# Attention and mixture-of-experts block: the opening's weights, rope tables and second rope rearranged

**Trace summary.** One profiled execution on the slowest core, in us unless ns is written; L12 is line 12 of the kernel. 1 busy time (PEld: TensorE's weight loads), 2 busy tenths in 40 slices (PEclk: granted clock), 3 DMA queues, 4 the chain that ended last, 5 costly groups with the idle time before them and its releaser, 6 DMA issues.

```text
span 712.3 us, 15500 instructions
## 1 busy us (share of the span) xinstructions
PE 624.3 (88%) x4412; PEld 582.4 (82%) x4412; DVE 564.4 (79%) x1920; ACT 568.4 (80%) x2186; POOL 565.5 (79%) x599
## 2 busy tenths in 40 slices
PE   2667999999999999999999999998668789999970
PEld 2446999989998998998999889997557689999860
DVE  6799988888998988888898899999455575555476
ACT  5869999999989999999998999998655256666543
POOL 5889889999999999999999989998853324665565
PEclk9879999999999999999999999999899899999995
DMA  8012499742000000000000000003222243443253
GB/s 335 1 30 98 152 334 334 196 4 43 2 2 1 2 1 2 1 2 1 1 2 1 2 0 3 1 24 105 106 82 70 96 120 105 120 130 120 79 218 118
DMA packets 50834, 54.20 MB, mean 76 GB/s; under 512 B 19808, under 2 KB 42336, under 8 KB 50624
## 3 DMA queue, kind: packets, MB, share of 16 engines
q1 hardware_dynamic: 47344, 43.84, 21.1%
q0 software_dynamic: 3408, 9.38, 3.6%
HBM read 23.76 MB, written 29.51 MB: 75 GB/s over the span
## 4 chain that ended last, share of the span: by engine, by line
POOL 46%; PE 27%; DVE 13%; issue 7%; ACT 5%; DMA 1%; another core or an unknown queue 0%; SPq 0%; POOLq 0%; ACTq 0%; DVEq 0%
POOL ropes L1717 10%; POOL ropes L1709 10%; POOL ropes L1712 8%; POOL rs L1698 8%; PE pQ L456 3%; PE pQ L458 2%; PE pQ L457 2%; POOL hrow L1731 2%; PE pO L456 2%; POOL osb L1738 2%; POOL lr L1698 2%; PE pO L457 2%; PE pO L458 1%; PE pS L456 1%; PE pA L725 1%
## 5 line engine op out<-in xcount | busy, mean ns | idle before, releaser
L456 PE MATMUL pQ<-W 128*128 128x512 f32 (+2 forms) x334 | 118.5, 355 | 10.8 <-DVE ropes L1216 6.6
L872 ACT ACTIVATE P<-P,nmx 128x128 f32<-128x128 f32 (+1 forms) x256 | 118.7, 490 | 0.6 <-DVE nmx L1237 0.6
L457 PE MATMUL pQ<-W 128*128 128x512 f32 (+2 forms) x334 | 114.4, 342 | 0.0
L458 PE MATMUL pQ<-W 128*128 128x512 f32 (+2 forms) x334 | 114.0, 341 | 0.0
L1709 POOL TENSOR_TENSOR ropes<-ropes 128x640 f32<-128x640 f32 x64 | 100.5, 1570 | 12.9 <-DVE ropes L1216 12.9
L880 ACT ACTIVATE P<-P,rinv 128x128 f32<-128x128 f32 (+1 forms) x256 | 105.7, 480 | 3.7 <-DVE rinv L1243 3.5
L456 PE MATMUL pO<-W 128*128 128x256 f32 (+1 forms) x323 | 95.4, 295 | 13.0 <-issue 5.7
L1717 POOL TENSOR_TENSOR ropes<-ropes 128x640 f32<-128x640 f32 x64 | 102.2, 1596 | 5.0
L1247 DVE TENSOR_TENSOR W<-pP,W 128x384 fp32r<-128x384 f32 x128 | 70.4, 550 | 39.6 <-ACT W L885 38.2
L457 PE MATMUL pO<-W 128*128 128x256 f32 (+1 forms) x323 | 91.9, 284 | 0.0
L857 ACT ACTIVATE ropes<-pQ 128x128 f32<-128x128 f32 x320 | 88.2, 298 | 4.2 <-POOL ropes L1717 4.2
(11 more groups left out here) (237 smaller groups left out, 2212.2 us busy)
## 6 DMA issues: line engine op xcount, KB each, us to landing
xs<-stage SPq DMA_DIRECT2D x1, 17550.0 KB, 58.3
stage<-xs SPq DMA_DIRECT2D x39, 130.0 KB
ropes<-in_ew SPq DMA_DIRECT2D x8, 608.0 KB
stage<-in_wqkv SPq DMA_DIRECT2D x3, 768.0 KB, 8.1
stage<-ys SPq DMA_DIRECT2D x4, 512.0 KB, 5.7
ropes<-ys SPq DMA_DIRECT2D x4, 512.0 KB, 8.5
out<-X SPq DMA_DIRECT2D x8, 256.0 KB, 2.0
X<-in_wo SPq DMA_DIRECT2D x1, 1536.0 KB, 12.5
```

The source lines that it names most:

```text
L456: e.matmul(out, lh, rh, start=start, stop=False, skip_group_check=True)
L457: e.matmul(out, lh, rl, start=False, stop=False, skip_group_check=True)
L458: return e.matmul(out, ll, rh, start=False, stop=stop, skip_group_check=True)
L872: a = e.activation(P[:, z, span(t)], P[:, z, span(t)], ACT.Exp, bias=nmx[:, z, t:t + 1], scale=-1.0, accum_out=sums[:, z, t:t + 1])
```

**Timings so far.**

| what | value |
|---|---|
| median of 3 executions | 714.28 us (714.21 to 715.12) |
| the profiled execution | 714.55 us, its span 712.3 us |
| busy: PE, PEld, DVE, ACT, POOL | 88%, 82%, 79%, 80%, 79% |
| chain of waits that ended last | POOL 46%, PE 27%, DVE 13%, issue 7%, ACT 5% |
| POOL's three rope lines L1717, L1709, L1712 and the root L1698 in that chain | 10%, 10%, 8%, 8% |
| busy tenths in 40 slices of 17.8 us, the first ten: PE | 2 6 6 7 9 9 9 9 9 9 |
| the same, DVE | 6 7 9 9 9 8 8 8 8 9 |
| the same, ACT | 5 8 6 9 9 9 9 9 9 9 |
| the same, POOL | 5 8 8 9 8 8 9 9 9 9 |
| granted TensorE clock, tenths of full speed, the same slices | 9 8 7 9 9 9 9 9 9 9 |

**Computes.**

```python
x = x + layernorm(attn(layernorm(x), ...))            # x: (8, 256, 256)
x = x + layernorm(ffn(layernorm(x), ...))

def attn(x, w_qkv, w_o, qn_g, qn_b, kn_g, kn_b):      # H, HKV, D = 16, 4, 128
    qkv = einsum('bsh,oh->bso', x, w_qkv)
    q, k, v = split(qkv, ...)                         # 16 q heads, 4 k heads, 4 v heads
    q = layernorm(q) * qn_g + qn_b
    k = layernorm(k) * kn_g + kn_b
    q = q * cos + rotate_half(q) * sin
    k = k * cos + rotate_half(k) * sin
    w = softmax(mask(q k^T / sqrt(D)))                # causal, k and v shared by 4 q heads
    return einsum('bsd,od->bso', (w v), w_o)
```

**Change tried.** The table work changes hands: GpSimd now makes the tables of tile 0 and VectorE those of tile 1. The scaling of the gains by 1/sqrt(D) goes from GpSimd to ScalarE, the mean of the first group's second weight half from ScalarE to VectorE. For the unit u = 1 GpSimd computes only the root; the add, the scaling and the addition of TB are done on VectorE, in `rope_end(1)` at step 4. The second group's weights are centred at step 2 and split at step 4 instead of before step 0 and at steps 1 and 2. Groups 2 and 3 are prepared one to two steps later, the output weights are split at steps 11 to 18 instead of 5 to 12, and the constants of the router at step 19 instead of 16.

```diff
-MEAN = {(2, 0): 2, (2, 1): 3, (3, 0): 6, (3, 1): 7}
-CENTRE = {(2, 0): 4, (2, 1): 4, (3, 0): 8, (3, 1): 8}
-HI = {(2, 0): 4, (2, 1): 5, (3, 0): 8, (3, 1): 9}
-LO = {(2, 0): 5, (2, 1): 6, (3, 0): 9, (3, 1): 10}
-WOS = [5, 6, 7, 8, 9, 10, 11, 12]
-ZERO = 16
+MEAN = {(2, 0): 4, (2, 1): 5, (3, 0): 7, (3, 1): 8}
+CENTRE = {(2, 0): 6, (2, 1): 6, (3, 0): 9, (3, 1): 9}
+HI = {(2, 0): 6, (2, 1): 7, (3, 0): 9, (3, 1): 10}
+LO = {(2, 0): 7, (2, 1): 7, (3, 0): 10, (3, 1): 11}
+WOS = [11, 12, 13, 14, 15, 16, 17, 18]
+ZERO = 19
...
 # ScalarE
-            wq_mean(0, 1)
             wq_hi(0, 0)
+            ln1_hi(0)
+            e.wait_ge(s_dtab, 32)
+            e.activation(gb[:, 2:4, :], gb[:, 2:4, :], ACT.Copy, scale=float(D) ** -0.5).then_inc(s_gain, 1)
             wq_hi(0, 1)
-            ln1_hi(0)
             wq_mean(1, 0)
-            wq_mean(1, 1)
             spread(0, "A")
             spread(0, "C")
             for s in range(STEPS):
...
-                if s == 1:
+                if s == 2:
+                    wq_mean(1, 1)
+                    spread(1, "A")
+                    spread(1, "C")
+                if s == 4:
                     spread(0, "B")
                     wq_hi(1, 0)
                     wq_hi(1, 1)
-                if s == 2:
-                    spread(1, "A")
-                    spread(1, "C")
                     spread(1, "B")
...
 # VectorE
+            def rope_end(u):
+
+                z, z3 = u % 2, u % 3
+                v3 = t1[:, z3, :].rearrange("p (h d) -> p h d", h=5)
+                e.wait_ge(s_t2, 2 * u + 2)
+                e.tensor_tensor(t1[:, z3, :], t1[:, z3, :], t2[:, z, :], ALU.add).then_inc(s_tabB_d, 1)
+                e.wait_ge(s_tabB_d, 2)
+                e.wait_ge(s_rs, u + 1)
+                e.tensor_tensor(v3, v3, rs[:, z, :].unsqueeze(2).to_broadcast([128, 5, D]),
+                                ALU.mult).then_inc(s_tabB_d, 1)
+                e.wait_ge(s_tabB_d, 3)
+                e.wait_ge(s_spread, 6)
+                e.wait_ge(s_rope, u)
+                e.tensor_tensor(v3, v3, TB[:, u % 2, :, :], ALU.add).then_inc(s_rope, 1)
...
             ln1_stats(0)
-            wq_mean00()
+            wq_mean0(0)
             wq_centre(0, 0)
             ln1_apply(0)
+            wq_mean0(1)
             wq_centre(0, 1)
             ln1_lo(0)
             wq_lo(0, 1)
-            table0("A")
-            table0("C")
-            wq_centre(1, 0)
-            wq_centre(1, 1)
-            table0("B")
+            table1("A")
+            table1("C")
             for s in range(STEPS):
...
-                if s in (1, 2):
-                    wq_lo(1, s - 1)
+                if s == 2:
+                    wq_centre(1, 0)
+                    table1("B")
+                    wq_centre(1, 1)
+                if s == 4:
+                    wq_lo(1, 0)
+                    wq_lo(1, 1)
+                    rope_end(1)
...
 # GpSimd, rope(u)
                 root(5, ss[:, z, :], rs[:, z, :], 1.0 / D, (s_sq, 2 * u + 2), s_qvar, s_rs, u)
+                if u == 1:
+                    return
...
-                if u < 2:
-                    e.wait_ge(s_spread, (3, 6)[t])
+                if u == 0:
+                    e.wait_ge(s_spread, 5)
                 e.tensor_tensor(v3, v3, TB[:, t, :, :], ALU.add).then_inc(s_rope, 1)
...
 # GpSimd, before step 0
-            e.wait_ge(s_dtab, 32)
-            e.tensor_scalar(gb[:, 2:4, :], gb[:, 2:4, :], float(D) ** -0.5, None, ALU.mult).then_inc(s_gain, 1)
             e.wait_ge(s_wqhi, 1)
             e.tensor_tensor(WQ[:, 0, 1, 0, :], raw_q[0][:, 0, :], f(WQ[:, 0, 0, 0, :]),
                             ALU.subtract).then_inc(s_wqlo_p, 1)
             e.wait_ge(s_gain, 1)
-            put(TA[:, 1, :, :], cs[:, 0, 1, :], 0, False).then_inc(s_tab_p, 1)
-            put(TC[:, 1, :, :], cs[:, 1, 1, :], 0, True).then_inc(s_tab_p, 1)
+            put(TA[:, 0, :, :], cs[:, 0, 0, :], 0, False).then_inc(s_tab_p, 1)
+            put(TC[:, 0, :, :], cs[:, 1, 0, :], 0, True).then_inc(s_tab_p, 1)
...
```

More of the change, by code:

```diff
@@ L832, in spread @@
                 if t == 0:
+                    e.wait_ge(s_tab_p, "ACB".index(which) + 1)
+                else:
                     e.wait_ge(s_tab_d, "ACB".index(which) + 1)
-                else:
-                    e.wait_ge(s_tab_p, "ACB".index(which) + 1)
                 e.activation(dst[:, 2:5, :], dst[:, 1:2, :].to_broadcast([128, 3, D]), ACT.Copy).then_inc(s_spread, 1)
@@ L1159, in ln1_lo, with wq_mean0 @@
                                 f(hT[:, b % 2, 0, :, :]), ALU.subtract).then_inc(s_hT, 1)
[L1161 to L1164, removed]
+            def wq_mean0(kk):
+                m = wmean[:, 0, 5 * kk:5 * kk + 5]
+                e.wait_ge(s_dwq[kk], 16)
+                e.tensor_reduce(m, raw_q[0][:, kk, 0:QKW].rearrange("p (h d) -> p h d", h=5), AXX,
                                 ALU.add).then_inc(s_wsum, 1)
-                e.wait_ge(s_wsum, 1)
+                e.wait_ge(s_wsum, kk + 1)
                 e.tensor_scalar(m, m, 1.0 / D, None, ALU.mult).then_inc(s_wmean_d, 1)
@@ L1170, in wq_centre @@
                 qk = raw_q[g][:, kk, 0:QKW].rearrange("p (h d) -> p h d", h=5)
-                if (g, kk) == (0, 0):
-                    e.wait_ge(s_wmean_d, 1)
+                if g == 0:
+                    e.wait_ge(s_wmean_d, kk + 1)
                 else:
-                    e.wait_ge(s_wmean_a, 2 * g + kk)
+                    e.wait_ge(s_wmean_a, 2 * g + kk - 1)
                 e.tensor_tensor(qk, qk, wmean[:, g, 5 * kk:5 * kk + 5].unsqueeze(2).to_broadcast([128, 5, D]),
@@ L1189, in put, with table1 @@
                 return a
-            def table0(which):
-                dst = TAB[which][:, 0, :, :]
+            def table1(which):
+                dst = TAB[which][:, 1, :, :]
                 if which == "A":
                     e.wait_ge(s_gain, 1)
-                    put(dst, cs[:, 0, 0, :], 0, False).then_inc(s_tab_d, 1)
+                    put(dst, cs[:, 0, 1, :], 0, False).then_inc(s_tab_d, 1)
                 elif which == "C":
-                    put(dst, cs[:, 1, 0, :], 0, True).then_inc(s_tab_d, 1)
+                    put(dst, cs[:, 1, 1, :], 0, True).then_inc(s_tab_d, 1)
                 else:
-                    put(dst, cs[:, 0, 0, :], 1, False)
-                    put(ctmp[:, 0, :, :], cs[:, 1, 0, :], 1, True).then_inc(s_tabB_d, 1)
+                    put(dst, cs[:, 0, 1, :], 1, False)
+                    put(ctmp[:, 1, :, :], cs[:, 1, 1, :], 1, True).then_inc(s_tabB_d, 1)
                     e.wait_ge(s_tabB_d, 1)
-                    e.tensor_tensor(dst[:, 0:2, :], dst[:, 0:2, :], ctmp[:, 0, :, :], ALU.add).then_inc(s_tab_d, 1)
+                    e.tensor_tensor(dst[:, 0:2, :], dst[:, 0:2, :], ctmp[:, 1, :, :], ALU.add).then_inc(s_tab_d, 1)
+            def rope_end(u):
[11 more added lines that the diff above has]
+                e.tensor_tensor(v3, v3, TB[:, u % 2, :, :], ALU.add).then_inc(s_rope, 1)
             def rope(u, y):
@@ L1209, in rope @@
                 if u < 2:
-                    e.wait_ge(s_spread, (2, 5)[t])
+                    e.wait_ge(s_spread, (2, 4)[t])
                 e.tensor_tensor(t1[:, z3, h0 * D:h1 * D], pQ[:, h0 * D:h1 * D],
@@ L1707, in rope @@
                 root(5, ss[:, z, :], rs[:, z, :], 1.0 / D, (s_sq, 2 * u + 2), s_qvar, s_rs, u)
+                if u == 1:
+                    return
+                k = u + 1 if u == 0 else u
                 e.wait_ge(s_t2, 2 * u + 2)
                 e.tensor_tensor(t1[:, z3, :], t1[:, z3, :], t2[:, z, :], ALU.add).then_inc(s_add, 1)
-                e.wait_ge(s_add, u + 1)
+                e.wait_ge(s_add, k)
                 e.wait_ge(s_rs, u + 1)
@@ L1713, in rope @@
                                 ALU.mult).then_inc(s_mul, 1)
-                e.wait_ge(s_mul, u + 1)
-                if u < 2:
-                    e.wait_ge(s_spread, (3, 6)[t])
+                e.wait_ge(s_mul, k)
+                if u == 0:
+                    e.wait_ge(s_spread, 5)
                 e.tensor_tensor(v3, v3, TB[:, t, :, :], ALU.add).then_inc(s_rope, 1)
@@ L1896, in _ @@
             e.wait_ge(s_gain, 1)
-            put(TA[:, 1, :, :], cs[:, 0, 1, :], 0, False).then_inc(s_tab_p, 1)
-            put(TC[:, 1, :, :], cs[:, 1, 1, :], 0, True).then_inc(s_tab_p, 1)
-            put(TB[:, 1, :, :], cs[:, 0, 1, :], 1, False)
-            put(ctmp[:, 1, :, :], cs[:, 1, 1, :], 1, True).then_inc(s_tabB_p, 1)
+            put(TA[:, 0, :, :], cs[:, 0, 0, :], 0, False).then_inc(s_tab_p, 1)
+            put(TC[:, 0, :, :], cs[:, 1, 0, :], 0, True).then_inc(s_tab_p, 1)
+            put(TB[:, 0, :, :], cs[:, 0, 0, :], 1, False)
+            put(ctmp[:, 0, :, :], cs[:, 1, 0, :], 1, True).then_inc(s_tabB_p, 1)
             e.wait_ge(s_tabB_p, 1)
-            e.tensor_tensor(TB[:, 1, 0:2, :], TB[:, 1, 0:2, :], ctmp[:, 1, :, :], ALU.add).then_inc(s_tab_p, 1)
```

(1 more changed line is left out.)

**Forecast.** The prediction took GpSimd, almost without gaps from its first root to the ropes' end, to bound the kernel, VectorE's order setting the opening's pace; -4 - 5 + 2 + 1 = -6 us gave 708.3 us, range 704.0 to 712.5.

**Outcome.** The edit hardly moved the run time (+0.35%).

The changed kernel takes 716.47 us (median of 17, 714.02 to 721.61), the kernel before beside it 714.24 us (median of 18, 713.0 to 715.78). The ratio is 1.0035, with a 95% interval of 1.002 to 1.0051: slower by about 2.5 us.

A forecast was written before the change was run, and what follows sets the result against it.

The forecast's parts named there:

- GpSimd's first root moves up by about 4 us: Opening: with centring and VectorE's table B behind unit 0's products, the root at 20.62 us starts at some 16.5 us.
- Unit 1's three operations leave GpSimd and take 4.96 us off the path: Unit 1's add, scaling and TB leave GpSimd in the opening: 1.55 + 1.26 + 2.15 = 4.96 us.
- 2 us off, since the second group's split holds unit 2: Split at step 4, in front of unit 2's matmuls: unit 2 is ready later than GpSimd, costing 2 us of the gain.
- the whole 9: Gain forecast on GpSimd in the opening, 9 us: about 4 from the earlier root, 4.96 from unit 1's operations.
- The splits at steps 11 to 18 cost 1 us, by crowding: Output weights' splits move to steps where ScalarE and VectorE are at 90% or more; gives back an estimated 1 us.
- The strongest way to slower: Eight later splits delay softmax and rope products, late weights hold TensorE at steps 8, 12: over 8 us, near 717; slower 0.10.

**Why the prediction was wrong.**

The forecast was 708.3 us, 704.0 to 712.5; it came out at 716.47 us, slower by 0.35% (ratio 1.002 to 1.0051). The main cause is a new wait: at step 19 VectorE and GpSimd stand for 4.06 and 4.38 us until the router's table has been loaded, and all engines behind them. With that one use of the table moved to step 23 and nothing else altered the kernel takes 710.38 us, 0.9962 of the kernel before and 5.2 us less than the changed kernel by the two ratios. The late splits alone, put into the kernel before, make it slower by 0.51%, with the same wait, of 4.28 us on GpSimd, in the trace. From the start of unit 8 to that of unit 30 the three traces with the wait need 166.1 to 166.9 us, the seven without it (the kernel before among them) 160.0 to 160.5 us.

- *GpSimd's first root moves up by about 4 us.* Right: 20.62 to 16.42 us.
- *Unit 1's three operations leave GpSimd and take 4.96 us off the path.* Wrong as a term of the path. GpSimd was the engine without gaps before; after the change it idles 9.06 us in front of unit 2, so what leaves it there only lengthens the idle time. With the three operations put back on GpSimd, in the kernel with both mends (table B moved behind the splits of step 4, and the use of the router's table moved to step 23), unit 2 starts at 31.09 us instead of 31.27.
- *2 us off, since the second group's split holds unit 2.* This is the step of the opening that failed: the wait for the split was not worth 2 us, it took the whole 9. Unit 2's root starts at 33.98 us against 33.66 us before. The forecast put the centring and table B (VectorE's share of the table TB) "behind unit 0's products" and stopped there; it did not lay the same work in front of unit 1's products and the split that unit 2 needs, on one engine that works in order. Step 2 of VectorE takes 6.4 us (17.49 to 23.88). Its table B came to lie beside GpSimd's first rope and its three groups took 1.78, 1.54 and 1.64 us; moved behind the splits, beside a root of GpSimd's, they took 0.41, 0.48 and 0.42 us. That move alone brings TensorE to unit 2 at 23.97 instead of 26.68 us and the time to 713.95 us, 1.9 us less (the two intervals just overlap). Part of the loss is TensorE's clock, for which the forecast had no term: after its 7.28 us without work it stands at 0.50 of full speed while unit 2 is multiplied, an estimated 1.7 us from the spacing of the matmuls.
- *Why table B took so long, as far as shown:* the operation of 1.64 us began at 21.51 us, while an addition of GpSimd ran from 21.20 to 22.86 us, and ended 0.29 us behind that one. The Trainium skill, "SBUF — State Buffer", section "SBUF: two separate sides", says that VectorE with two operands from SBUF and GpSimd share a pair of ports as an exclusive lock, and that the one that comes second is blocked for the whole instruction; the trace agrees, with 1.64 us beside GpSimd's addition against 0.42 us beside its root.
- *The splits at steps 11 to 18 cost 1 us, by crowding.* Wrong in kind, and the step that brought the main cause. The crowding is small: from unit 4 to unit 8 the changed kernel loses 0.2 us on the kernel before. What the forecast missed is what hangs on the last split: SyncE loads x into the place of the raw output weights, and the router's table behind x. The splits end six steps later and the use of the table moved by only three. So the table, issued at 64.11 us and used at 79.73 us before, was issued at 88.81 us and landed 5.56 us later, with its users already standing.
- *The strongest way to slower, 717 us by crowded splits and late weights of groups 2 and 3.* The time was near, the mechanism was another.
- *A term that nobody forecast.* Behind the ropes the traces show one of two lengths, 222.1 us or 226.3 to 227.8 us from the last root to the end. In the kernel with both mends it took 222.1 us in the trace; with three memsets of 128x1 added on GpSimd, 0.16 us of work, it took 227.6 us, and the median rose from 0.9931 to 0.9995 of the kernel before, 4.6 us. The same three on VectorE, in the kernel with unit 1's operations back on GpSimd, which had the longer time already, changed nothing. So the length seems to hang on GpSimd's instruction stream, from which the change takes the three operations of unit 1. It isn't the whole of it: the executions of one and the same kernel fall into two groups too. And it isn't shown against the unused tile that the memsets write, or against the opening's shift of up to 0.8 us.

The sum, then: +5.2 us for the wait, +1 to +2.4 us for an opening that has lost its gain (the start of unit 8 against the kernel before, in the traces of the changed kernel and of the one with the table's use at step 23), and -4.6 us behind the ropes give +1.6 to +3.0 us; measured were 2.2 us between the medians. That the changed kernel has the shorter length in most executions isn't shown by a trace: its profiled execution has the longer one (226.3 us) and took 722.7 us, 6.2 us above the median. It is argued from the sum and the three memsets, and the spread of the executions agrees: of 19 executions of the changed kernel (the 17 of the median and two more), 14 took 714.02 to 717.51 us, and five, the profiled one among them, 719.80 to 724.25 us.

With both mends the kernel takes 708.32 us, the forecast time, and not for the forecast reason: the opening gives 0.6 us of it, by the start of unit 30, and most of the rest lies behind the ropes.

What stays open: what holds ScalarE for 2.4 us twice at about 555 us in the longer length, and whether and why three instructions on another engine, 530 us earlier, decide on it. The Trainium skill, "Runtime: NRT & Kernel Launch", section "Instruction fetch mechanics", says that each engine gets its instructions in blocks by a DMA queue of its own. That such a load is what ScalarE waits for, the trace speaks against: in the run with the three memsets on GpSimd no load of instructions is under way between 549.4 and 575.4 us, and both waits lie between 554.9 and 560.3 us.

**What to carry to other kernels.**

Work that is taken out of the way of one wait is put in front of another: write out the new order of that engine up to the next two units, with the durations that the operations have beside their new neighbours. When the last use of a buffer moves, follow the loads that wait for the buffer, and the loads queued behind those, to their first users. Time taken off an engine without gaps counts only as far as its next input comes earlier too.

**What the runs showed of the hardware.**

An addition of VectorE over 256 columns of two SBUF operands took 0.42 us beside a root of 128x5 elements on GpSimd, and 1.64 us beside an addition of 128x640 on GpSimd. With three memsets of one column on GpSimd at 26 us, into an added unused tile, a part that begins 460 us later took 227.6 us instead of 222.1, with the starts of the ropes in between shifted by less than 1 us; which of the additions does it isn't shown. A load of 149.5 KB, issued 1.4 us after the first of three loads of 512 KB, landed 5.56 us after its issue. TensorE's granted clock was at 0.50 (1.2 GHz) from 25 to 35 us after 7.28 us without a matmul, and its matmuls over 512 columns then followed each other every 0.43 us, against 0.23 us at clock 1.00 (2.4 GHz) before.
